# The group loop of a sparse attention, turned by three steps, and ScalarE's probes in another order

**Profiler page.** One profiled execution on the slowest core, in us unless ns is written; L12 is line 12 of the kernel. 1 busy time (PEld: TensorE's weight loads), 2 busy tenths in 40 slices (PEclk: granted clock), 3 DMA queues, 4 the chain that ended last, 5 costly groups with the idle time before them and its releaser, 6 DMA issues. The chain is left out here.

```text
span 5422.0 us, 87793 instructions
## 1 busy us (share of the span) xinstructions
PE 3991.8 (74%) x22724; PEld 2262.4 (42%) x22724; DVE 3637.7 (67%) x15533; ACT 3162.2 (58%) x5196; POOL 1685.5 (31%) x1119
## 2 busy tenths in 40 slices
PE   6578888777627776776677677767876777677779
PEld 5434444344414443344344434433443444344434
DVE  2222322788778886888688778868886888688821
ACT  1011111688527875886588568857884788478700
POOL 0000000354214433443354244424542444244300
PEclk8788888567656765667567666765675667566789
DMA  2220001100100001001100100010001000100044
GB/s 95 89 88 40 39 40 44 36 22 18 45 15 18 22 32 38 19 19 34 37 20 20 46 26 17 22 45 22 22 22 45 23 18 28 44 19 22 23 146 136
DMA packets 135206, 210.97 MB, mean 39 GB/s; under 512 B 30265, under 2 KB 97349, under 8 KB 130117
## 3 DMA queue, kind: packets, MB, share of 16 engines
q1 hardware_dynamic: 85510, 154.09, 8.5%
q10 hardware_dynamic: 49120, 50.71, 2.7%
HBM read 151.53 MB, written 53.22 MB: 38 GB/s over the span
## 5 line engine op out<-in xcount | busy, mean ns | idle before, releaser
L883 POOL TENSOR_TENSOR near<-side,gap 128x512 f32<-128x512 fp8e4 (+14 forms) x480 | 1070.4, 2248 | 1844.1 <-DVE gap L1280 1144.5
L1053 ACT ACTIVATE junk<-gap,thr 128x512 fp8e4<-128x512 f32 (+14 forms) x960 | 1204.3, 1255 | 265.0 <-DVE thr L1165 223.9
L913 PE MATMUL at_ps_s<-at_kt,at_qt 32*128 32x512 f32 (+3 forms) x2560 | 987.7, 906 | 284.5 <-DVE gap L1144 241.0
L1193 DVE MAX8 cand<-near 128x8 f32<-128x128 f32 (+20 forms) x5280 | 932.6, 252 | 75.7 <-POOL near L883 65.8
L945 PE MATMUL at_ps_o<-pt,v_sb 128*32 128x128 f32 x8704 | 544.9, 329 | 553.5 <-ACT pt L1037 549.5
L1144 DVE TENSOR_SCALAR_CACHE_REDUCE gap<-at_ps_s 128x1024 f32<-128x1024 f32 (+7 forms) x768 | 670.0, 910 | 350.2 <-PE at_ps_s L920 184.9
L933 PE MATMUL at_ps_t<-at_id_sb,gap 128*128 128x128 f32 x4352 | 832.2, 334 | 0.0
L1037 ACT ACTIVATE pt<-at_ps_t 128x512 f32<-128x512 f32 x1088 | 633.3, 593 | 318.2 <-PE at_ps_t L933 317.3
L1053 ACT ACTIVATE side<-gap,thr 128x512 fp8e4<-128x512 f32 (+14 forms) x480 | 601.6, 1253 | 271.4 <-DVE thr L1183 250.1
L1280 DVE SCALAR_TENSOR_TENSOR gap<-gap,cut,exps 128x512 f32<-128x512 f32 (+14 forms) x480 | 653.4, 1415 | 133.6 <-issue 88.3
L933 PEld LDWEIGHTS at_ps_t<-at_id_sb,gap 128*128 128x128 f32 x4352 | 592.0, 170 | 239.6 <-issue 230.8
(11 more groups left out here) (172 smaller groups left out, 3710.5 us busy)
## 6 DMA issues: line engine op xcount, KB each, us to landing
f_xt<-xt_d SPq DMA_DIRECT2D x128, 512.0 KB
qk_d<-qk SPq DMA_DIRECT2D x16, 1024.0 KB, 3.9
xin<-x SPq DMA_DIRECT2D x16, 512.0 KB, 3.9
xt_d<-xt ACTq DMA_DIRECT2D x16, 512.0 KB, 2.7
h_xt<-xt_d ACTq DMA_DIRECT2D x4, 2048.0 KB, 14.1
w_sb<-wqk SPq DMA_DIRECT2D x8, 1024.0 KB, 6.7
at_kt<-qk_d SPq DMA_DIRECT2D x8, 1024.0 KB, 6.9
at_qt<-qk_d SPq DMA_DIRECT2D x128, 64.0 KB, 2.6
```

The source lines that it names most:

```text
L883: nc.gpsimd.tensor_tensor(near[:, r % 2, 0:n], side[:, r, 0:n], gap_of(s, r, n), ALU.mult).then_inc(near_ready, 1)
L913: mm = pe.matmul(ps_s[:, ch % 2, k:k + w], qt[rows, s % 4], kt[rows, k0 + k:k0 + k + w], start=True, stop=not diagonal, skip_group_check=True)
L1053: nc.scalar.activation(signs, gap_of(s, r, N), ACT.Sign, bias=thr[:, s % 3, r:r + 1], scale=-ODD, accum_out=sums[:, s % 2, n, r:r + 1], sa ...
L1193: last = V.max(cand[:, r, p], near[:, r % 2, p * N // PARTS:(p + 1) * N // PARTS])
```

**Old kernel.**

| | before |
|---|---|
| median of 3 runs | 5421.88 us (5415.79 to 5432.88) |
| profiled execution, its own time | 5423.82 us |
| its span in the profile | 5422.0 us |
| TensorE (matmul) busy | 3991.8 us, 74% |
| VectorE busy | 3637.7 us, 67% |
| ScalarE busy | 3162.2 us, 58% |
| GpSimd busy | 1685.5 us, 31% |
| mean granted clock of TensorE | 0.697 |
| keys of a group loaded, first and last of 8 | at 943.1 and 4606.6 us |

**Reference program.**

```python
xn = _layernorm(x)                                  # 2048 tokens x 1024
draft = einsum('bhqd,bhkd->bhqk', qr, kr)           # 32 heads of 32, 8 KV heads
draft = draft + where(causal_future, neg, 0)
num_remain = max(min(Sq, 128), Sq - int(Sq * 0.9))  # 204
_, draft_indices = top_k(draft, num_remain)
mask[..., draft_indices] = 0 (elsewhere neg, and neg where causal_future)
attn = softmax(draft / sqrt(32) + mask)
out = einsum('bhqk,bhkd->bhqd', attn, v)
x = x + out @ Wo.T + ffn(xn)
```

**Modification.** Each engine's program over a group becomes a function `program(g, first, last)`. The steps 0 to 2 of group 0 stand alone, a loop of seven turns runs the steps 3 to 18, and a last call runs the steps 3 to 18 of group 7 without a next one. Steps 16 to 18 of a turn are at once the last of a group and the first, 0 to 2, of the next; tile numbers from 16 on mean the next group. The loops are made with a hint for the back edge. Keys, values, weights and statistics of the next group are loaded within the turn.

In ScalarE's step the first probes are now those of tile k+1 and stand between the second and the third probes of tile k; each of the three probes has its own semaphore. VectorE's first correction moves from behind the third head's candidates to the head of the step. The stores of the attention's output are issued after the second list of probes, one step earlier by number.

```diff
+        self.tile = 2 * batches()
+def hinted(nc, engine, times):
+    return nc.Fori(0, times, engines=(engine,), hint_back_edge=True)
...
+        LAST = G - 1
+        def steps(first, last):
+            def known(v):
+                return v >= 0 and (v < NB or not last)
+            def searched(v):
+                return known(v) and plan.search[v]
+            return (range(0, 3) if first else range(3, NB + 3)), known, searched
...
 # every engine
-            with act.Fori(0, G) as g:
+            program(0, True, False)
+            with hinted(nc, mybir.EngineType.Activation, LAST) as g:
+                program(g, False, False)
+            program(LAST, False, True)
...
 # TensorE
-                    ahead = [(k + 1, p) for p in pairs(k + 1)[1 if k else 0:]] if k + 1 < NB else []
+                    ahead = [(k + 1, p) for p in pairs(k + 1)[1 if k and (k + 1) % NB else 0:]] if known(k + 1) else []
...
 # ScalarE
-                    probes = [[lambda r=r, n=n: probe(k, n, r) for r in range(R)] if here else [] for n in range(3)]
+                    first_probes = [lambda r=r: probe(k + 1, 0, r) for r in range(R)] if searched(k + 1) else []
+                    later = [[lambda r=r, n=n: probe(k, n, r) for r in range(R)] if searched(k) else [] for n in (1, 2)]
+                    probes = [later[0], first_probes, later[1]]
...
-                        if n == 0 and k - 4 >= 0:
-                            store(k - 4)
+                        if n == 1 and known(k - 3):
+                            store(k - 3)
...
 # VectorE
+                    if here:
+                        better_guess(k, 1)
                     if mine:
...
                         for r in range(R):
                             candidates(k - 1, r, between)
-                            if r == 2 and here:
-                                better_guess(k, 1)
                         assert not ahead
                         rounds(k - 1)
                     else:
...
-                        if here:
-                            better_guess(k, 1)
```

More of the change, by code:

```diff
@@ L666, in __init__ @@
     def __init__(self):
-        self.tile = batches()
+        self.tile = 2 * batches()
         self.keys = [P * (b + 1) for b in self.tile]
@@ L674, in __init__ @@
         self.search0 = before(self.search)
-        self.n = len(self.tile)
+        self.n = len(batches())
         widest = lambda first, slots: max(self.tile[first::slots]) + 1
@@ L755, in attention_program @@
         pool_turns = sem("pool_turns")
+        load_turns = sem("load_turns")
         thr_ready = [sem(f"thr_ready{n}") for n in range(3)]
-        probed = sem("probed")
+        probed = [sem(f"probed{n}") for n in range(3)]
         near_ready = sem("near_ready")
@@ L822, in _ @@
                 sp.dma_start(dst[:], src).then_inc(consts_in, 16)
[L823 to L852, removed]
@@ new lines, in load_k, with load_guess, load_v @@
+            def load_k(g, d):
+                sp.wait_ge(scores_ready, PRIMED + CH * g + CH * d)
+                sp.sem_inc(load_turns)
+                sp.dma_start(kt[:], qk_d[g + d, 0]).then_inc(qk_in, 16)
+            def load_guess(g, d):
+                sp.wait_ge(thr_ready[2], PRIMED + SE * g + SE * d)
+                sp.sem_inc(load_turns)
+                sp.dma_start(guess[:], stat_d[g + d].rearrange("p a (t r) -> p a t r", r=R)).then_inc(guess_in, 16)
+            def load_v(g, d):
+                sp.wait_ge(pv_done, PRIMED + BL * g + BL * d)
+                sp.sem_inc(load_turns)
+                sp.dma_start(v_sb[:], vt_d[:, :, g + d].rearrange("t p d -> p t d")).then_inc(v_in, 16)
@@ new lines, in load_forward, with load_q @@
+            def load_forward(g, d):
+                sp.wait_ge(f_summed, PRIMED + T * g + T * d)
+                sp.sem_inc(load_turns)
+                sp.dma_start(f_weights[:], wf[:, :, bass.ds((g + d) * P, P)]).then_inc(f_weights_in, 16)
+                sp.dma_start(f_bias[:], bb[:, bass.ds((g + d) * P, P)]).then_inc(f_weights_in, 16)
+            def load_q(g, s):
+                sp.wait_ge(scores_ready, PRIMED + CH * g + (plan.chunk0[s - 3] if s >= 4 else 0))
+                sp.sem_inc(load_turns)
+                sp.dma_start(qt[:, s % 4], qk_d[g + s // NB, 1, :, bass.ts(plan.tile[s], P)]).then_inc(q_in[s % 4], 16)
@@ new lines, in load_tile @@
+            def load_tile(g, t):
+                sp.wait_ge(f_summed, PRIMED + T * g + (t - 1 if t >= 2 else 0))
+                sp.sem_inc(load_turns)
+                sp.dma_start(f_xt[:, t % 2], xt_d[t % T]).then_inc(f_tile_in[t % 2], 16)
+                sp.dma_start(f_zp[:, t % 2], zp_d[:, bass.ts(t % T, P)]).then_inc(f_tile_in[t % 2], 16)
+            load_k(0, 0)
+            for s in range(4):
+                load_q(0, s)
+            load_guess(0, 0)
+            load_v(0, 0)
+            load_forward(0, 0)
@@ new lines, in _, with rest @@
+            load_tile(0, 0)
+            load_tile(0, 1)
+            load_q(0, 4)
+            load_q(0, 5)
+            load_tile(0, 2)
+            def rest(g):
+                for s in range(6, NB):
+                    load_q(g, s)
+                    load_tile(g, s - 3)
+            with hinted(nc, mybir.EngineType.SP, LAST) as g:
+                rest(g)
+                load_q(g, NB)
+                load_tile(g, T - 3)
+                load_q(g, NB + 1)
+                load_tile(g, T - 2)
+                load_q(g, NB + 2)
+                load_k(g, 1)
+                load_q(g, NB + 3)
+                load_tile(g, T - 1)
+                load_tile(g, T)
+                load_guess(g, 1)
+                load_q(g, NB + 4)
+                load_forward(g, 1)
+                load_tile(g, T + 1)
+                load_q(g, NB + 5)
+                load_tile(g, T + 2)
+                load_v(g, 1)
@@ L854, in _ @@
+            rest(LAST)
+            for t in range(T - 3, T):
+                load_tile(LAST, t)
         @block.gpsimd
@@ L856, in _, with program @@
             nc.gpsimd.memset(ones[:], 1.0).then_inc(ones_ready, 1)
-            with pool.Fori(0, G) as g:
+            def program(g, first, last):
+                ks, known, searched = steps(first, last)
                 def turn_to_gaps(s):
@@ L862, in turn_to_gaps @@
                     if plan.search[s]:
-                        if plan.search0[s] == 0:
-                            pool.wait_ge(guess_in, PRIMED + 16 * g + 16)
+                        if s % NB == 1:
+                            pool.wait_ge(guess_in, PRIMED + 16 * g + 16 * (s // NB) + 16)
                             pool.sem_inc(pool_turns)
-                        nc.gpsimd.tensor_tensor(thr[:, s % 3], row_max[:, s % 2], guess[:, 0, plan.tile[s]], ALU.subtract).then_inc(thr_ready[0], 1)
+                        nc.gpsimd.tensor_tensor(thr[:, s % NB % 3], row_max[:, s % 2], guess[:, 0, plan.tile[s]], ALU.subtract).then_inc(thr_ready[0], 1)
                     for r in range(R):
@@ L875, in pick_near @@
                     n = plan.keys[s]
-                    pool.wait_ge(probed, PRIMED + 3 * R * m + 2 * R + r + 1)
+                    pool.wait_ge(probed[2], PRIMED + R * m + r + 1)
                     pool.sem_inc(pool_turns)
@@ L883, in pick_near @@
                     nc.gpsimd.tensor_tensor(near[:, r % 2, 0:n], side[:, r, 0:n], gap_of(s, r, n), ALU.mult).then_inc(near_ready, 1)
-                turn_to_gaps(0)
-                for k in range(NB + 1):
-                    if 0 <= k - 1 < NB and plan.search[k - 1]:
+                if first:
+                    turn_to_gaps(0)
+                for k in ks:
+                    if searched(k - 1):
                         for r in range(2, R):
                             pick_near(k - 1, r)
-                    if k + 1 < NB:
+                    if known(k + 1):
                         turn_to_gaps(k + 1)
-                    if k < NB and plan.search[k]:
+                    if searched(k):
                         for r in range(2):
                             pick_near(k, r)
+            program(0, True, False)
+            with hinted(nc, mybir.EngineType.Pool, LAST) as g:
+                program(g, False, False)
+            program(LAST, False, True)
         @block.tensor
@@ L899, in _, with program @@
             pe.wait_ge(ones_ready, PRIMED + 1)
-            with pe.Fori(0, G) as g:
+            def program(g, first, last):
+                ks, known, searched = steps(first, last)
                 def scores(s, pair):
@@ L904, in scores @@
                     if ch == plan.chunk0[s]:
+                        if s % NB == 0:
+                            pe.wait_ge(qk_in, PRIMED + 16 * g + 16 * (s // NB) + 16)
                         pe.wait_ge(q_in[s % 4], PRIMED + 16 * (NB // 4) * g + 16 * (s // 4) + 16)
@@ L909, in scores @@
                         diagonal = k0 + k + w == plan.keys[s]
-                        last = k + 512 >= n
+                        end = k + 512 >= n
```

(129 more changed lines are left out.)

**After the run.** Change in run time: +8.1%.

The changed kernel takes 5864.56 us (5850.06 to 5876.37) against 5420.35 us of the kernel before on the same chip, a ratio of 1.0814 (95% interval 1.0784 to 1.0845): 444 us slower. The prediction of 5190 us is missed on the wrong side.

The account below looks back on a forecast made before the run. VectorE was taken to set the pace, working about 12 of 15 us when the group loop is full. The sum was 5422 - 155 - 75 = 5192 us; predicted 5190 us, 8 times in 10 between 5110 and 5310 us.

Parts of the forecast that it names:

- The change does two things: Whole change: groups no longer drain before the next starts (155 us gained), and ScalarE starts second probes earlier (75 us gained).
- the list of VectorE's order: VectorE's step, order claimed fixed: candidates, three rounds, settle, second correction, four keeps; no size given.
- The seams, 7 x 22 = 155 us: Between groups: each drain wastes about 22 us; joining seven group ends to the next beginning saves 155 us.
- The second probes, 75 us: Before VectorE's second correction: probes started at the step's head remove half of its 148.5 us wait, 75 us.
- The next tile's first probes put the third probes back by 2 to 3 us: ScalarE's order: first probes need GpSimd's gaps and end near 2297, where third probes had started at 2294.54.
- these 2 to 3 us are covered: ScalarE's third probes: their delay costs nothing, as GpSimd used their output only at 2303.52, after the keeps.
- The prediction's strongest way to the slow side: Searched steps: third probes and last exponential 2.5 us late, uncovered, 300 us; about 5565 us; slower given 0.08.

Follow-up runs that it names:

- the turned loop alone: The changed kernel with ScalarE's three lists of probes and VectorE's first correction put back to the order of before: 5359.70 us, 0.9881 of before.

**Why the prediction was wrong.**

The main cause of the loss is that the first correction was moved to the head of the step, where its small operations run against GpSimd's products. Two of them, on 128x4 elements, went from 162 and 334 ns to 2059 and 1785 ns each, 401.7 us over 120 tiles, and a third from 153 to 397 ns, 29 us. With GpSimd made to wait for the correction before it begins its products, and the threshold written last, both took 0.16 us again and the kernel fell from 5864.56 to 5469.80 us; with the correction moved ahead of the keeps instead, while GpSimd is idle, it fell to 5499.36 us.

The mechanism, as the trace shows it: an operation of VectorE with two inputs in SBUF, started while a GpSimd product is running, ends when that product ends (in one tile at 3480.40 and 3483.30, with products of 2.9 us from 3477.45; so did each of the 104 and 82 executions of the two that took over 0.35 us, to within 0.06 us). GpSimd then starts its next product, and another such operation of VectorE is held until that one ends. The Trainium skill, page "SBUF — State Buffer", section "Who interferes with whom", says that a VectorE instruction with two SBUF inputs contends with a GpSimd instruction that reads SBUF; its section "Summary: rules for kernel authors" adds that the second one to issue is blocked until the first has finished. By that rule the trace agrees: 2.82 and 2.90 us of hold-up beside products of 2.9 us.

Step by step:

- **"The change does two things", the turned loop and ScalarE's order.** This is the step that failed. The moved first correction is a third thing, and the prediction put it at nothing without a reason: it has no term in the sum, and it is not in the list of VectorE's order. In the trace of before it stood, in a wide tile, in a gap of GpSimd's work (2274.40 to 2281.13 us); what GpSimd does at the new place was not asked. The hold-up there cost 395 us. The row of GpSimd's products that it quoted, started by the last keep at 2303.52, named the very moment to which the correction was being moved. The trace of before also held a sign: one of the correction's operations had a mean of 334 ns beside 155 for its neighbour.
- **The seams, 7 x 22 = 155 us.** The waste at a seam was about right, the gain from it too large by more than two: with the turned loop alone the kernel took 5359.70 us, 63 us less. The stretch over the seam shrank by 21 us, from 65.3 to 44.0, which is 149 us over seven seams, but a group only by 10.6 us, from 519.0 to 508.4. The term left out what the other steps would grow by: 5.2 us in the two last steps of a group, which took in the next group's first tiles, and 5.5 us in the others, partly by a longer wait for the second probes (177.7 and not 149.0 us in all).
- **The second probes, 75 us.** Half of the 148.5 us that VectorE's second correction waited for these probes was counted as won. The wait went away altogether (0.0 us), the first correction came to wait 34.3 us for its own probes, and nothing was left in the time. The first probes of the next tile wait for GpSimd's gaps (703.9 us of ScalarE's time), and what stands behind them comes late.
- **The next tile's first probes put the third probes back by 2 to 3 us, and "these 2 to 3 us are covered".** The prediction looked at the third probes alone. Behind the first probes stood also the block copies and the forward copy, for which TensorE waits before it raises VectorE's flag: 2.3 us of waiting for it became 243.0. With the hold-up removed, ScalarE's new order and the correction's new place cost 110 us (5469.80 against 5359.70 us with the old order); putting those copies ahead of the first probes gave 65 us back (5404.72 us) and cut the flag's wait from 239.1 to 31.5 us. Beside the last 45 us stand VectorE's waits for an exponential that comes behind the first probes, 137.1 us against 13.3, and for GpSimd's products, 92.1 against 57.8, and ScalarE's wait of 444.4 us for the forward branch; none was tried by itself, and the cause of this share stays open.

The parts, as three differences of measured times in a row: 395 us lost by the hold-up, 110 us by ScalarE's order, the correction's new place and GpSimd's wait for it together, and 63 us won by the turn. They give 395 + 110 - 63 = 442 us, by construction the whole loss (444 us against the first measurement of the kernel before, 5420.35 us, and 442 against the second, 5422.26 us); that they add up shows nothing more. The prediction's strongest way to the slow side, about 5565 us by uncovered third probes, named another mechanism and lay 300 us under the measured time.

**What to carry to other kernels.**

Before a small VectorE operation is moved, look at GpSimd's row at the new place: with two inputs in SBUF it can cost the rest of the GpSimd instruction that is running, 2 us here and not 0.16. This shows as a longer mean duration in the groups by line, not as a wait, so a rise of busy time at an equal count of instructions is the sign to look for. When work that depends on a third engine is put ahead of other work in an engine's order, price all that stands behind it, the copies for the neighbour as well.

**What was not expected of the hardware.**

The held operations came in turns: when one of GpSimd's products ended, the held operation ended with it, in one tile one more of VectorE's went through (the correction's fourth, in 0.15 us at 3480.32), and the next product held the following one for its full length. Two tiny operations thus cost nearly two products, 2.06 + 1.79 us on average, though GpSimd's products became no longer (mean 2245 ns against 2248 ns before). And a wait more on GpSimd, ahead of a tile's first product, made the kernel 395 us faster.

It was not only operations with two inputs. The correction's first operation reads one tile in SBUF (TENSOR_SCALAR on 128x4 elements, 0.17 us); 8 of its 120 executions in the changed kernel took up to 1.54 us, and 24 in the kernel before up to 0.87 us, and each ended within 0.06 us of the end of a product. Nor was it only products: 40 executions of the correction's last operation in the kernel before ended with GpSimd's gap instructions, after up to 1.02 us.
